# A gated mixture-of-slots kernel: a one-hot and statistics moved into VectorE's opening wait, x added ahead of the shifts, other steps reordered

## The diff under test

VectorE: `make_onehot(1)` and `token_stats1(3)` run before the first logit pass; `mark_begun(3)` runs just before the second batch's `least_over_tokens`. GpSimd: the roots `scale1(1, 3)` and `scale1(3, 4)` become `scale1(1, 2)` and `scale1(2, 4)`, and `add_x(2)` runs before the first batch's shifts. ScalarE: the first `exp_C` follows the copies of batch 1, and `scaled_product(2)` stands ahead of `out_C(0, 1)` and `out_rows(0)`. TensorE: `count(1)` and `count(2)` come earlier, the second logit tile of batch 1 and the transposes are reordered. The last batch is written in three transfers (two tiles, one, one) instead of two.

```diff
@@ sync
-            for k in range(2):
-                sp.wait_ge(y_tile_ready, (k + 1) * HALF)
-                sp.dma_start(out[B - 1].rearrange("(p t) d -> p (t d)", t=NT)[:, k * HALF * D:(k + 1) * HALF * D],
-                             y_sb[:, B - 1, k * HALF * D:(k + 1) * HALF * D]).then_inc(st_y, 16)
-            sp.wait_ge(st_y, 16 * (B + 1))
+            for t0, t1 in ((0, HALF), (HALF, NT - 1), (NT - 1, NT)):
+                sp.wait_ge(y_tile_ready, t1)
+                sp.dma_start(out[B - 1].rearrange("(p t) d -> p (t d)", t=NT)[:, t0 * D:t1 * D],
+                             y_sb[:, B - 1, t0 * D:t1 * D]).then_inc(st_y, 16)
+            sp.wait_ge(st_y, 16 * (B + 2))
@@ gpsimd
             scale2(0)
-            scale1(1, 3)
+            scale1(1, 2)
+            scale1(2, B)
             add_x(1)
...
             for b in range(B):
                 if b + 1 < B:
                     scale2(b + 1)
-                if b == 1:
-                    scale1(3, 4)
                 if b + 1 < B:
                     centred(b + 1)
                 if b:
                     if b + 1 < B:
                         scaled(b + 1)
+                if b == 0:
+                    add_x(2)
                 if b < B - 1:
                     shift(b, ON_V[b])
                     if b == 1:
                         add_x(3)
                     for t in range(ON_V[b] + 1, NT):
                         shift(b, t)
-                        if b == 0 and t == HALF:
-                            add_x(2)
@@ scalar
             for b in range(1, B):
                 patches(b)
-            exp_C(0, 0)
             scaled_product(1)
             act.wait_ge(s_depp, 2)
             nc.scalar.activation(depool[:, 1:, :], pM[0:PL + 1, 0:(B - 1) * D].rearrange("p (b d) -> p b d", d=D), ACT.Copy,
                                  scale=tanh_g[0:PL + 1, 0:1]).then_inc(s_dep, 1)
+            exp_C(0, 0)
...
                     exp_C(b, 3)
                     if b:
                         round_slotsT(b - 1)
+                    else:
+                        scaled_product(2)
                     out_C(b, 1)
                     out_rows(b)
                     if b == 0:
                         exp_D(0, 0)
-                    if b + 2 < B:
-                        scaled_product(b + 2)
+                    if b == 1:
+                        scaled_product(3)
@@ vector
             token_stats1(2)
             mark_begun(2)
+            make_onehot(1)
+            token_stats1(3)
 
             for b in range(B):
                 scaled_logits(b, 0)
                 scaled_logits(b, 1)
-                if b == 0:
-                    make_onehot(1)
                 least_of_slots(b, 1)
-                if b == 1:
-                    token_stats1(3)
...
                     least_of_slots(b, 2)
-                if b == 1:
-                    mark_begun(3)
                 scaled_logits(b, 3)
...
                 elif b + 1 < B:
                     rest_x1T(b + 1)
+                    if b == 1:
+                        mark_begun(3)
                     least_over_tokens(b)
@@ tensor
             last.then_inc(s_slotT, 1)
+            count(1)
             tr_x1(0)
...
             logits(0, 0)
             logits(0, 1)
-            count(1)
...
+                    if b == 0:
+                        count(2)
                     tr_x1(b + 1)
                     tr_C(b, 0)
-                    if b:
+                    if b == 0:
+                        product_W(2)
+                        tr_cmin(0)
+                        logits(1, 0)
+                        tr_nm(0)
+                        tr_C(0, 1)
+                        logits(1, 1)
+                    else:
+                        tr_C(b, 1)
                         tr_slots(b - 1)
-                    else:
-                        product_W(2)
-                    tr_cmin(b)
-                    tr_C(b, 1)
-                    if b == 1:
-                        product_W(3)
-                    if b == 0:
-                        count(2)
-                        logits(1, 0)
-                    tr_nm(b)
-                    if b == 0:
-                        logits(1, 1)
-                    elif b == 1:
-                        count(3)
+                        tr_cmin(b)
+                        if b == 1:
+                            product_W(3)
+                        tr_nm(b)
+                        if b == 1:
+                            count(3)
                     tr_C(b, 2)
                     tr_C(b, 3)
```

## What the kernel has to compute

```python
# B=4 batches, N=512 tokens, D=128; ctx is 77 x 256; E=8 experts of S=64 slots; hidden 512
def xattn(e, patch, lens):                 # e = layernorm(x)
    h = rmsnorm(e, g_res) @ W_in.T + b_in
    p = rmsnorm(patch, g_init)[..., :128]
    s = scan(p)                            # decayed sums over the 77 patches
    plug = clip(cumsum(boundary_mask(lens), axis=1) - 1, 0, 76)
    return s[batch, plug] + h              # in the kernel: one-hot (77 x 512) matmul

def ffn(x):                                # x = layernorm(x1)
    xn, sn = rmsnorm(x, gamma), rmsnorm(slot_embeds, slot_gamma)
    logits   = einsum('bnd,esd->bnes', xn, sn)
    dispatch = softmax(logits, axis=1)     # over the tokens
    combine  = softmax(logits.reshape(b, n, e * s), axis=-1)
    slots = einsum('bnd,bnes->besd', xn, dispatch)
    eo = gelu(slots @ w1 + b1) @ w2 + b2   # per expert
    return einsum('bmd,bnm->bnd', eo, combine)

x1  = x  + tanh(g_xattn) * xattn(layernorm(x), ctx, lens)
out = x1 + tanh(g_ffn)   * ffn(layernorm(x1))
```

## Where the time went without the edit

| what | before |
|---|---|
| median of three runs | 110.09 us (110.06 to 110.45) |
| profiled execution, its own time | 110.0 us |
| its span | 108.2 us |
| TensorE (PE) busy | 101.2 us, 94% |
| VectorE (DVE) busy | 69.3 us, 64% |
| ScalarE (ACT) busy | 60.4 us, 56% |
| GpSimd (POOL) busy | 53.7 us, 50% |
| chain that ended last | PE 73%, DVE 12%, POOL 6%, ACT 4%, issue 3% |
| granted TensorE clock, all 40 slices | 9 (90% or more of full speed) |

### Its profile

One profiled execution on the slowest core, in us unless ns is written; L12 is line 12 of the kernel. 1 busy time (PEld: TensorE's weight loads), 2 busy tenths in 40 slices (PEclk: granted clock), 3 DMA queues, 4 the chain that ended last, 5 costly groups with the idle time before them and its releaser, 6 DMA issues.

```text
span 108.2 us, 2149 instructions
## 1 busy us (share of the span) xinstructions
PE 101.2 (94%) x761; PEld 89.7 (83%) x761; DVE 69.3 (64%) x178; ACT 60.4 (56%) x147; POOL 53.7 (50%) x69
## 2 busy tenths in 40 slices
PE   5999897989896999988999999999999999999990
PEld 2578654779695987977799899999999999999990
DVE  4599849998899567976997975654442125107251
ACT  3179659755996595968986784855334550000000
POOL 5199895995999689971999500033234000000000
PEclk9999999999999999999999999999999999999999
DMA  3899999991000000000000000000000000001331
GB/s 60 242 326 386 331 354 332 332 323 35 0 0 0 3 6 0 0 0 0 6 0 0 0 0 0 6 0 0 0 0 9 0 0 0 0 6 48 146 139 55
DMA packets 8644, 8.51 MB, mean 79 GB/s; under 512 B 770, under 2 KB 6202, under 8 KB 8634
## 3 DMA queue, kind: packets, MB, share of 16 engines
q1 hardware_dynamic: 8455, 8.30, 24.1%
q10 hardware_dynamic: 179, 0.08, 0.3%
HBM read 7.33 MB, written 1.05 MB: 77 GB/s over the span
## 4 chain that ended last, share of the span: by engine, by line
PE 73%; DVE 12%; POOL 6%; ACT 4%; issue 3%; DVEq 0%; ACTq 0%
PE pM L1201 7%; PE pL L1223 7%; PE pU L1201 7%; PE pM L1009 5%; PE pL L1189 5%; PE pL L962 4%; POOL negL L395 4%; PE pR L1223 3%; PE pT L912 3%; PE pV L1189 3%; POOL x L370 2%; DVE negL L674 2%; PE pT L974 2%; PE pR L1189 2%; PE pL L959 2%
## 5 line engine op out<-in xcount | busy, mean ns | idle before, releaser
L405 POOL TENSOR_TENSOR w_lo<-w_sb,w_hi 128x512 fp32r<-128x512 f32 x8 | 10.2, 1273 | 16.8 <-DVE w_hi L868 12.9
L395 POOL TENSOR_TENSOR negL<-rows,negL 128x512 f32<-128x512 f32 x9 | 11.4, 1284 | 5.2 <-ACT rows L537 5.2
L674 DVE TENSOR_SCALAR_CACHE_REDUCE negL<-pL,c 128x512 f32<-128x512 f32 x16 | 11.7, 746 | 3.4 <-PE pL L959 1.7
L509 ACT ACTIVATE C<-negL,nmC 128x512 f32<-128x512 f32 x16 | 11.5, 722 | 1.6 <-DVE negL L674 1.6
L1009 PEld LDWEIGHTS pM<-zs,negL 128*128 128x128 f32 x72 | 9.3, 191 | 2.2 <-ACT negL L518 1.4
L1009 PE MATMUL pM<-zs,negL 128*128 128x129 f32 x72 | 10.6, 283 | 0.4 <-ACT negL L518 0.3
L518 ACT ACTIVATE negL<-negL 128x512 f32<-128x512 f32 x15 | 9.4, 638 | 1.6 <-POOL negL L395 1.3
L626 ACT ACTIVATE C<-pL,cst 128x256 f32<-128x256 f32 x16 | 6.8, 483 | 4.9 <-PE pL L1189 4.9
L528 ACT ACTIVATE CT<-pT 128x512 f32<-128x512 f32 x14 | 8.0, 605 | 2.1 <-PE pT L974 2.1
L974 PE MATMUL pT<-ident,C 128*128 128x128 f32 x64 | 8.9, 272 | 0.0
L357 POOL TENSOR_TENSOR c<-var,half_neg 128x4 f32<-128x4 f32 (+1 forms) x7 | 8.0, 1137 | 0.7
(11 more groups left out here) (216 smaller groups left out, 266.0 us busy)
## 6 DMA issues: line engine op xcount, KB each, us to landing
w_sb<-in_L_ffn_w SPq DMA_DIRECT2D x16, 256.0 KB, 6.6
x_sb<-in_x SPq DMA_DIRECT2D x4, 256.0 KB, 4.7
xT<-in_xT SPq DMA_DIRECT2D x3, 256.0 KB, 5.4
out_y<-x_sb SPq DMA_DIRECT2D x3, 256.0 KB, 2.0
b_sb<-in_L_ffn_b SPq DMA_DIRECT2D x1, 512.0 KB, 6.6
slot_raw<-in_L_ffn_slot_embeds SPq DMA_DIRECT2D x1, 256.0 KB, 3.7
out_y<-x_sb SPq DMA_DIRECT2D x2, 128.0 KB, 1.7
CT<-in_ctx SPq DMA_DIRECT2D x1, 234.0 KB
```

What stands on the lines that cost most here:

```text
L395: nc.gpsimd.tensor_tensor(negL[:, b % 2, t, :], rows[:], negL[:, b % 2, t, :], ALU.subtract).then_inc(shifted, 1)
L405: nc.gpsimd.tensor_tensor(w1_lo[:, e % W_RING, :], w1_sb[:, e, :], w1_hi[:, e % W_RING, :].bitcast(F32), ALU.subtract).then_inc(w_lo_ready, 1)
L509: nc.scalar.activation(C[:, t, :], negL[:, b % 2, t, :], ACT.Exp, bias=nmC[:, b, t:t + 1], scale=-1.0, accum_out=sumC[:, b, t:t + 1]).then ...
L674: nc.vector.tensor_scalar(negL[:, b % 2, t, :], pL[t % 2][:], c2[:, b, t:t + 1], None, ALU.mult, ALU.min, accum_out=nmC[:, b, t:t + 1]).th ...
```

## Forecast, written ahead of the run

A relay between engines, not one engine, was taken to bound the stretch changed. Savings 0.3 + 1.0 + 0.3 - 0.2 + 0.1 = 1.5 us, less 0.1 us for collisions, gave 1.4 us: 108.7 us, range 107.9 to 109.7 us.

## Measured

| | before | after |
|---|---|---|
| median | 110.11 us (110.06 to 110.45) | 108.51 us (108.26 to 108.89) |
| profiled execution, its own time | 110.0 us | 108.26 us |
| its span | 108.2 us | 106.4 us |

The account below looks back on a forecast made before the run.

Parts of the forecast that it names:

- GpSimd's wait before its first shift: First batch's shifts: the third batch's add of x ahead fills 1.15 us idle; last shift ends about 1.0 us earlier.
- The opening: Before the first logits: one-hot and statistics fit VectorE's 1.56 us wait; GpSimd's add of x hardly earlier; saves 0.3 us.
- VectorE's relief: Second batch: VectorE loses 0.76 us of statistics and 0.93 us of marks, counting only partly, perhaps 0.3 us saved.
- The marks: Moved into a wait before the second batch's minima, they may give 0.2 us back.
- collisions: Whole kernel: 0.1 us taken off the summed saving of 1.5 us.
- the 0.1 us booked for it: End of kernel: copying out the last tile in a smaller transfer may save 0.1 us.
- The fear: Before the shifts: scaled copies and one C copy delay the row copy some 0.7 us; 110.8 us; slower given 0.07.
- one more C copy: ScalarE, ahead of the row copy: an extra C copy said to join four scaled copies in delaying it some 0.7 us.

## Looking back

### Why the prediction was right

The kernel took 108.51 us against 110.11 us before, 1.60 us less; 108.7 us was forecast (107.9 to 109.7 us, faster at 0.85), a saving of 1.4 us.

**The main cause is GpSimd's wait before its first shift.** Before, GpSimd stood idle for 1.15 us until ScalarE had copied out the rows of the slots' minima, and only after two shifts added the third batch's x, 1.28 us, between the shifts. With the add ahead of the shifts the wait is gone, and the stretch from its previous add to its last shift fell from 13.56 to 12.39 us, 1.17 us. With that one move, and the scaled copies that feed it, made alone in the old kernel, the stretch fell to 12.40 us and the kernel took 109.50 us beside 110.63 us, 1.13 us less. The prediction gave this step 1.0 us; it measured 1.17 us.

The saving reached the end by way of VectorE, and partly by luck. In the kernel before and in the one with this move alone, VectorE comes to the slot scales (the reciprocals of the finished slots' sums) 2.53 us after the last shift; in the kernels where it waits for TensorE there, the distance is 1.91 us. So it was VectorE, 0.62 us late, that set this step, and an earlier end of the shifts would not by itself have moved it. VectorE came earlier too: by 0.68 us because it had waited 0.62 us for GpSimd's late add, and by 0.46 us because its marks of the begun patches, which stand between its logit passes there, met only the end of a GpSimd multiply and took 0.55 us instead of 1.01 us. The prediction had the first of these in its chain, but not the second. In the changed kernel the slot scales follow the last shift by 1.91 us, and from 19.76 to 31.83 us the chain of waits runs through TensorE alone: there is little left to gain from GpSimd's order here.

**It is not the only lever on that wait.** With the add put back alone in the changed kernel, only 0.45 us of idle time came back and the kernel took 109.10 us, against 108.62 us for the changed kernel on that chip. TensorE's new order and the earlier operations of the opening had brought the row copy forward too, together by 0.69 us counted from the previous add, of which TensorE's order gives 0.16 to 0.32 us; with the add and TensorE's order both back the wait was 0.77 us and the kernel took 109.32 us. With TensorE's order back alone, nothing was lost (108.69 us). So the parts of this change must not be added up: beside the early add the other two are nearly without effect on this stretch, and without it they give 0.7 us. From GpSimd's add of the second batch's x to the last output tile the change saves 1.59 us, the early add alone 1.18 us, and all of the change but the early add 1.09 us. The early add is enough for most of the saving, but not needed for most of it; what they share is the wait.

**The opening was over-counted, as far as these two traces go.** The prediction booked 0.3 us for the one-hot and the statistics in VectorE's opening wait. They did fit (1.56 us of wait before, 0.23 us after), and VectorE joined the second batch's x 0.25 us earlier. But GpSimd's add of that x began at 17.55 us in both kernels, held by the longer root of 1.64 us as the prediction said, so the opening adds no term of its own here, and shows only in the earlier row copy. It may be worth more in other executions. In three kernels with the same opening and later steps put back, that add came 2.18 to 2.34 us after the first logit pass, against 2.74 us in both traces of the changed kernel and 2.72 us before. And where both kernels were measured side by side once more, the changed one took 2.01 us less, of which 1.58 us lie between that add and the last output tile (86.55 us, against 88.13 us in the trace of the kernel before); what is left has room for the 0.3 us booked, but is within the scatter of the runs. No run had the whole old opening with all the rest changed.

**VectorE's relief was mis-sized.** The prediction counted 0.3 us for taking 0.76 us of statistics and 0.93 us of marks out of the second batch's passes. Between the last shift and the slot scales it measured 0.62 us: 2.53 us before, 1.91 us after, and 2.54 us again with this work put back and the add of x early. Before, VectorE came to the slot scales after TensorE had finished the slots; now it waits 0.28 us for them.

**The marks cost what was booked, by another sum.** The prediction gave back 0.2 us for the marks ahead of the second batch's minima; the stretch grew by 0.21 us, from 7.18 to 7.39 us. With the marks back in their old place and TensorE's new order kept it was 6.84 us, so beside that order the marks cost 0.55 us: they hide the 0.34 us (7.18 to 6.84 us) that the order would give by itself, since with the marks in place the stretch is 7.39 us in either order. They cost that much because GpSimd's multiply ran at the same time (33.42 to 34.46 us) and the marks, started at 33.53 us, took 1.21 us; in the opening the third batch's marks take 0.52 us. The Trainium skill, "SBUF — State Buffer", section "Who interferes with whom", says that a VectorE tensor_scalar in a 2-port mode and a GpSimd instruction exclude each other for the whole of it, and that the one that issues first blocks the other. The traces agree: the multiply had started first, and in all eight the marks end 0.28 or 0.29 us after it ends, whether they began 0.1 or 0.8 us after its start. They do not agree for every GpSimd instruction: in four traces a GpSimd root (128 x 4, 1.02 us) had started 0.03 to 0.21 us ahead of the third batch's marks, and these still took 0.52 or 0.53 us. There the measurement decides.

**The sum.** 1.17 + 0.62 - 0.21 = 1.58 us, and the last output tile indeed starts 1.59 us earlier (105.68 and 104.09 us). The prediction had 0.3 + 1.0 + 0.3 - 0.2 + 0.1 = 1.5 us, less 0.1 us for collisions: too much in the opening, too little on both engines after it, and it was luck that the errors nearly cancelled. From that tile's start to the end of the span it is 2.43 and 2.52 us in the two traces with the old last transfers and 2.30 to 2.38 us in the six with the split one, so the 0.1 us booked for it fits; it was not run by itself, and the difference is near the rounding of the spans. The fear that ScalarE's four scaled copies would delay the row copy by 0.7 us did not come true: even with TensorE's old order the row copy ended at 26.12 us, before GpSimd was done with the add at 26.80 us. The "one more C copy" ahead of the row copy was a misreading: both kernels copy C out twice before it (21.10 and 23.31 us before, 21.11 and 24.25 us after).

### What to carry to other kernels

When an engine waits for a result and has an independent operation standing behind that result, put the operation into the wait: it saves the smaller of the two, here 1.15 to 1.17 us for an add of 1.28 us. Several parts of a change may work on the same wait; test each one alone and taken out, since a part that loses nothing when removed (TensorE's order, 0.07 us) may still be worth 0.2 to 0.3 us without its neighbour. Before moving work into a free slot of VectorE, look at what GpSimd does in that slot: the one-hot and the statistics kept their 0.74 and 0.75 us in the new place, but the marks went to 1.21 us beside a GpSimd multiply. And an operation that comes earlier saves only what the engine that sets the pace gets of it, so look which one that is before and after.

### What the runs showed that was not expected

VectorE's marks (77 x 512, float32 to bfloat16) take 0.52 us in the opening (the third batch's), 1.01 us beside GpSimd's multiply in the kernel before, 1.21 us in the kernel after, 0.93 us in the kernel with VectorE's work back, and 0.55 us in the one with the early add alone. The multiply takes 1.03 to 1.05 us in each. The marks' ends are 32.39, 34.74, 31.41 and 32.49 us, the multiply's 32.10, 34.46, 31.12 and 32.21 us: it is the multiply's end that sets them.

The four scaled copies on ScalarE (1.14 us) ahead of the row copy cost nothing: made early in the old kernel, they leave the row copy 7.90 us after the add of the second batch's x, against 7.89 us without, as ScalarE had been waiting 1.53 us before that copy.

From the second batch's second shift on, all six kernels of the table take 64.84 to 64.87 us to the last output tile, so what is gained in the first 40 us arrives whole.
